# Token lookup for the first batch alone in the setup, and a last post stage with two banks and four slots

## The edit

In the setup the four steps of the trained-row lookup are done for the eight tiles of the first batch alone; the columns of the other seven batches are done in stage -1, at steps 0, 3, 6 and 9, with the conversion to integers at step 12. GpSimd no longer waits for the lookup and the stored adapted rows before its first gathers, only before the first overlay. In the last post stage (b == B) the tiles start every two steps from step 7 instead of every three from step 6; odd tiles transpose and multiply in the bank ps_x, even ones in ps_b; the skip takes turns in the four slots of emb, and h in q_h and xn, four slots together. The waits on the loads are split by slot. Left out below are places that only take the step, the bank or the slot from the new functions.

```diff
...
@@ -45,9 +45,9 @@
-def post_step(t):
-
-    return 6 + 3 * t
+def post_step(t, b):
+
+    return 7 + 2 * t if b == B else 6 + 3 * t
...
@@ -150,10 +150,22 @@
+        def post_bank(t, b):
+
+            return ps_x if b == B and t % 2 else ps_b
+
+        def h_rows(t, b):
+
+            return xn[:, t % 2, :] if b == B and t % 4 >= 2 else q_h[:, t % 2, :]
+
+        def xd_rows(t, b):
+
+            return emb[:, t % 4, :] if b == B else q_xd[:, 0, :]
+
         s_const, s_ids, s_stage, s_wload = sem("const_loaded"), sem("ids_loaded"), sem("table_built"), sem("weights_loaded")
         s_iota, s_zero, s_setup, s_split, s_wsplit = (
             sem("iota_done"), sem("zero_done"), sem("setup_done"), sem("split_done"), sem("wo_split"))
-        s_tm, s_ta = sem("table_mm"), sem("table_stored")
+        s_tm, s_ta, s_rows = sem("table_mm"), sem("table_stored"), sem("table_rows")
...
@@ -172,8 +184,8 @@
-        s_qh = [sem("post_h_even"), sem("post_h_odd")]
-        s_ql, s_qx = [sem("post_load_even"), sem("post_load_odd")], sem("post_load_xg")
+        s_qh = [sem(f"post_h{k}") for k in range(4)]
+        s_ql, s_qx = [sem("post_load_even"), sem("post_load_odd")], [sem(f"post_load_x{k}") for k in range(4)]
...
@@ -297,25 +309,34 @@
-                            if h == post_step(t) - 3:
+                            if h == post_step(t, b) - 3:
 
                                 wait(sp, s_xs[t % 2], 16 * (half + 1))
                                 wait(sp, s_gs[t % 2], 16 * (half + 1))
-                                wait(sp, s_yf, n)
+                                if b == B:
+                                    wait(sp, s_xn, TILES * B)
+                                    wait(sp, s_hs[t // 2 % 2], 32 * 2 * B)
+                                    wait(sp, s_yf, n - 3 if t >= 4 else 0)
+                                else:
+                                    wait(sp, s_yf, n)
                                 wait(sp, s_qt, n - 1)
-                                sp.dma_start(q_xd[:, 0, :], xd_dram[rows(b - 1, t), :]).then_inc(s_qx, 16)
+                                sp.dma_start(xd_rows(t, b), xd_dram[rows(b - 1, t), :]).then_inc(s_qx[t % 4], 16)
                                 sp.dma_start(q_gate[:, t % 2, :], gate_dram[rows(b - 1, t), :]).then_inc(s_ql[t % 2], 16)
-                            if h == post_step(t) - 1:
+                            if h == post_step(t, b) - 1:
                                 wait(sp, s_hs[t // 2 % 2], 32 * (2 * (b - 1) + t // 4 + 1))
-                                wait(sp, s_store[t % 2], 32 * half)
-                                sp.dma_start(q_h[:, t % 2, :], h0_dram[rows(b - 1, t), :]).then_inc(s_qh[t % 2], 16)
-                            if h == min(post_step(t) + 5, H - 1):
+                                if b == B and t >= 2:
+                                    wait(sp, s_xs[t % 2], 16 * 4 * B)
+                                    wait(sp, s_store[t % 2], 32 * (half - 1))
+                                else:
+                                    wait(sp, s_store[t % 2], 32 * half)
+                                sp.dma_start(h_rows(t, b), h0_dram[rows(b - 1, t), :]).then_inc(s_qh[t % 4], 16)
+                            if h == min(post_step(t, b) + 5, H - 1):
                                 if t == 0:
                                     wait(sp, s_fx, 16 * (b - 1))
                                 wait(sp, s_x2, n + 1)
                                 sp.dma_start(xs_dram[P * t:P * t + P, :], x2[:, t % 2, :]).then_inc(s_store[t % 2], 16)
                                 wait(sp, s_base, n + 1)
-                                sp.dma_start(out[rows(b - 1, t), :], q_h[:, t % 2, :]).then_inc(s_store[t % 2], 16)
+                                sp.dma_start(out[rows(b - 1, t), :], h_rows(t, b)).then_inc(s_store[t % 2], 16)
...
@@ -339,9 +360,6 @@
-            pool.wait_ge(s_setup, 3)
-            pool.wait_ge(s_stage, 1)
-            pool.wait_ge(s_ta, 16)
...
@@ -353,6 +371,11 @@
+                if b == 0 and p == 0:
+                    wait(pool, s_setup, 3)
+                    wait(pool, s_ta, 16)
+                if b == 1 and p == 0:
+                    wait(pool, s_rows, 5)
...
@@ -651,11 +674,13 @@
-                            if h == post_step(t):
+                            if h == post_step(t, b):
                                 wait(pe, s_yf, n + 1)
-                                wait(pe, s_h1, n)
+                                wait(pe, s_h1, n - 1 if b == B and t else n)
+                                if b == B:
+                                    wait(pe, s_xtl, TILES * B)
                                 for k in range(KC):
-                                    last = pe.transpose(ps_b[:, P * k:P * k + P], q_gate[:, t % 2, P * k:P * k + P], ident[:, :])
+                                    last = pe.transpose(post_bank(t, b)[:, P * k:P * k + P], q_gate[:, t % 2, P * k:P * k + P], ident[:, :])
...
@@ -762,14 +787,25 @@
-            eq = x[:, 0, :, :].rearrange("p a b -> p (a b)").rearrange("p (t j) -> p t j", j=TRAIN)
-            link(dve.tensor_tensor(eq, id_f[:, :].unsqueeze(2).broadcast_to([P, B * TILES, TRAIN]),
-                                   tr_f.unsqueeze(1).broadcast_to([P, B * TILES, TRAIN]), ALU.is_equal))
+            eq_all = x[:, 0, :, :].rearrange("p a b -> p (a b)").rearrange("p (t j) -> p t j", j=TRAIN)
+
+            def table_rows(step, done, lo, hi):
+
+                ids_f, eq, n = id_f[:, lo:hi], eq_all[:, lo:hi, :], hi - lo
+                if step == 0:
+                    done(dve.tensor_tensor(eq, ids_f.unsqueeze(2).broadcast_to([P, n, TRAIN]),
+                                           tr_f.unsqueeze(1).broadcast_to([P, n, TRAIN]), ALU.is_equal))
+                if step == 1:
+                    done(dve.tensor_tensor(eq, eq, wrap_ids.unsqueeze(1).broadcast_to([P, n, TRAIN]), ALU.mult))
+                if step == 2:
+                    done(dve.tensor_reduce(ids_f, eq, axis=AX.X, op=ALU.max))
+                if step == 3:
+                    done(dve.tensor_scalar(ids_f, ids_f, -1.0, float(TRAIN), ALU.mult, ALU.add))
+
             link(dve.tensor_scalar(wrap_ids, slot_iota[:, 0:TRAIN], -1.0, float(TRAIN), ALU.mult, ALU.add))
-            link(dve.tensor_tensor(eq, eq, wrap_ids.unsqueeze(1).broadcast_to([P, B * TILES, TRAIN]), ALU.mult))
-            link(dve.tensor_reduce(id_f[:, :], eq, axis=AX.X, op=ALU.max))
-            link(dve.tensor_scalar(id_f[:, :], id_f[:, :], -1.0, float(TRAIN), ALU.mult, ALU.add))
-            dve.tensor_copy(row_i[:, :], id_f[:, :]).then_inc(s_setup, 1)
+            for step in range(4):
+                table_rows(step, link, 0, TILES)
+            dve.tensor_copy(row_i[:, 0:TILES], id_f[:, 0:TILES]).then_inc(s_setup, 1)
...
@@ -991,6 +1027,11 @@
+                    if b == -1 and h % 3 == 0 and h < 12:
+                        table_rows(h // 3, lambda ins: ins.then_inc(s_rows, 1), TILES, B * TILES)
+                        dve.wait_ge(s_rows, h // 3 + 1)
+                    if b == -1 and h == 12:
+                        dve.tensor_copy(row_i[:, TILES:B * TILES], id_f[:, TILES:B * TILES]).then_inc(s_rows, 1)
...
```

More of the change, by code:

```diff
@@ L380, in one @@
                             half = 4 * (b - 1) + t // 2
-                            if h == post_step(t) - 2:
-                                wait(pool, s_qx, 16 * (n + 1))
+                            if h == post_step(t, b) - 2:
+                                wait(pool, s_qx[t % 4], 16 * (2 * (b - 1) + t // 4 + 1))
                                 wait(pool, s_yr, 2 * GROUPS * b - 1 + t // 4)
-                                g = q_xd[:, 0, :].rearrange("p (h d) -> p h d", d=HD)
+                                g = xd_rows(t, b).rearrange("p (h d) -> p h d", d=HD)
                                 pool.tensor_tensor(g, g, y[:, (b - 1) % 2, t, :].unsqueeze(2).broadcast_to([P, H, HD]),
@@ L389, in one @@
                                 wait(pool, s_ym, n + 1)
-                                pool.tensor_tensor(q_gate[:, t % 2, :], q_gate[:, t % 2, :], q_xd[:, 0, :],
+                                pool.tensor_tensor(q_gate[:, t % 2, :], q_gate[:, t % 2, :], xd_rows(t, b),
                                                    ALU.mult).then_inc(s_yf, 1)
-                            if h == min(post_step(t) + 5, H - 1):
+                            if h == min(post_step(t, b) + 5, H - 1):
                                 wait(pool, s_x2, n + 1)
-                                pool.tensor_tensor(q_h[:, t % 2, :], q_h[:, t % 2, :], x2[:, t % 2, :], ALU.add).then_inc(s_base, 1)
+                                pool.tensor_tensor(h_rows(t, b), h_rows(t, b), x2[:, t % 2, :], ALU.add).then_inc(s_base, 1)
                     if ffn and h == FX_STEP:
@@ L495, in one @@
                             n = TILES * (b - 1) + t
-                            if h == post_step(t):
+                            if h == post_step(t, b):
```

(24 more changed lines are left out.)

## The program it belongs to

```python
def tok(x, W, delta, token_indices):              # W 32000 x 512, 64 trained rows
    W_adapted = W.at[token_indices].add(delta.reshape(512, 64).T)
    return W_adapted[x]                           # x: 8 x 1024 ids

def attn(x, Wx, Wg, bg, Wo, A, Dp):               # 32 heads, 128 states
    ssm_params = x @ Wx
    B_ssm, C_ssm, delta_bias = ssm_params[..., :n], ssm_params[..., n:2*n], ssm_params[..., 2*n:]
    gate = sigmoid(x @ Wg + bg)
    delta = softplus(delta_bias[..., :, None] + B_ssm[..., None, :])
    # h_t = exp(delta_t * A) * h_{t-1} + delta_t**2, over 1024 tokens
    y = einsum('blhn,bln->blh', hs, C_ssm)
    yh = y[..., None] + xg * Dp[None, None, :, None]
    return (yh.reshape(b, l, dm) * gate) @ Wo

def ffn(x, Wr, br, W1, b1, W2, b2):
    weights, idx = top_k((x @ Wr + br)[..., 0], 128)
    out_l = gelu(x[idx] @ W1 + b1) @ W2 + b2      # 512 -> 2048 -> 512
    return x.at[idx].add(softmax(weights)[..., None] * out_l)

h = tok(x, ...)
h = h + attn(layernorm(h), ...)
h = h + ffn(layernorm(h), ...)
```

## Baseline

| | |
|---|---|
| median of three runs | 1770.01 us |
| profiled execution, its own time | 1770.37 us |
| its span in the profile | 1768.6 us |
| granted TensorE clock, mean | 0.857 |
| VectorE, ScalarE, TensorE, GpSimd busy | 79%, 76%, 76%, 36% |
| from 0 to 36 us: VectorE busy, DMA share | 27.68 us, 0.37 |
| from 1611 to 1682 us: TensorE busy, granted clock | 54.02 us, 0.92 |
| the same stretch: DMA share, GB/s | 0.62, 204 |
| from 1682 to 1713 and from 1713 to 1769 us: TensorE busy | 8.31 us, 35.08 us |

### Its profile

How to read it: one execution, slowest core, us unless ns; L and a number is a source line. 1 busy time by engine, 2 the same in 40 slices (tenths; PEclk the granted TensorE clock), 3 DMA queues, 4 the chain that set the end, 5 groups by cost and what they waited for, 6 DMA issues and landing times.

```text
span 1768.6 us, 25561 instructions
## 1 busy us (share of the span) xinstructions
PE 1339.9 (76%) x9282; PEld 932.7 (53%) x9282; DVE 1400.9 (79%) x2022; ACT 1351.4 (76%) x1921; POOL 640.3 (36%) x427
## 2 busy tenths in 40 slices
PE   1867758775798778896898778896898648847736
PEld 0645536553576446763676356753576336526424
DVE  6347778998997889888987989788987898794340
ACT  0479999998789878998799888997799869941201
POOL 3433115452343353444343543345433123222210
PEclk9988868997799978997799888997899768868958
DMA  3432113433245443654254433644265304443624
GB/s 121 131 97 72 43 43 114 141 122 134 82 131 175 153 139 100 199 158 136 78 183 159 161 125 96 197 155 138 67 214 159 116 30 150 161 131 125 203 83 137
DMA packets 140673, 228.06 MB, mean 129 GB/s; under 512 B 18240, under 2 KB 51520, under 8 KB 140516
## 3 DMA queue, kind: packets, MB, share of 16 engines
q1 hardware_dynamic: 128436, 205.02, 35.5%
q0 software_dynamic: 12080, 21.15, 4.6%
HBM read 156.74 MB, written 86.11 MB: 137 GB/s over the span
## 4 chain that ended last, share of the span: by engine, by line
DVE 32%; PE 29%; ACT 22%; issue 12%; DMA 3%; POOL 1%; SPq 0%; DVEq 0%; POOLq 0%; ACTq 0%
DVE states L880 12%; PE ps_t L587 5%; ACT u L472 5%; ACT u L431 5%; PE ps_b L587 4%; ACT states L426 4%; PE ps_f L723 3%; PE ps_p L587 3%; PE ps_z L606 3%; DVE one_hot L842 3%; PE ps_y L617 2%; DVE one_hot L839 2%; DVE picked L905 2%; PE ps_f L730 2%; ACT u L481 2%
## 5 line engine op out<-in xcount | busy, mean ns | idle before, releaser
L880 DVE TENSOR_TENSOR_SCAN states<-u,states 128x1024 f32<-128x1024 f32 x256 | 623.4, 2435 | 28.5 <-ACT u L431 28.3
L606 PE MATMUL ps_z<-db_parts,head_sel 64*128 64x512 f32 x512 | 145.2, 563 | 200.5 <-ACT u L472 168.2
L431 ACT ACTIVATE u<-u,a_t 128x1024 f32<-128x1024 f32 x256 | 293.3, 1146 | 0.3
L472 ACT ACTIVATE u<-ps_z 128x1024 f32<-128x1024 f32 x256 | 260.3, 1017 | 40.2 <-PE ps_z L606 40.0
L386 POOL TENSOR_TENSOR q_xd<-q_xd,y 128x512 f32<-128x512 f32 x64 | 101.2, 1581 | 491.5 <-DMA q_xd<-skip 454.9
L481 ACT ACTIVATE u<-u 128x1024 f32<-128x1024 f32 x256 | 270.1, 1055 | 0.3
L426 ACT ACTIVATE states<-u 128x1024 f32<-128x1024 f32 x256 | 270.3, 1056 | 0.0
L606 PEld LDWEIGHTS ps_z<-db_parts,head_sel 64*128 64x128 f32 x512 | 53.5, 206 | 294.9 <-ACT u L472 217.5
L617 PE MATMUL ps_y<-states,b_and_c 128*32 128x128 f32 x4096 | 166.8, 313 | 43.4 <-DVE picked L905 30.5
L376 POOL TENSOR_TENSOR xn<-xn,dp_row 128x512 f32<-128x512 f32 x64 | 97.0, 1515 | 253.1 <-PE ps_x L636 252.7
L617 PEld LDWEIGHTS ps_y<-states,b_and_c 128*32 128x32 f32 x4096 | 124.7, 124 | 90.5 <-issue 65.8
(11 more groups left out here) (167 smaller groups left out, 2873.6 us busy)
## 6 DMA issues: line engine op xcount, KB each, us to landing
ffn_w<-W SPq DMA_DIRECT2D x128, 512.0 KB, 5.0
embedded<-emb SPq DMA_DIRECT2D x64, 256.0 KB, 3.6
skip<-xn SPq DMA_DIRECT2D x64, 256.0 KB, 3.1
gates<-gate SPq DMA_DIRECT2D x64, 256.0 KB
q_xd<-skip SPq DMA_DIRECT2D x64, 256.0 KB, 3.7
q_gate<-gates SPq DMA_DIRECT2D x64, 256.0 KB, 4.5
q_h<-embedded SPq DMA_DIRECT2D x64, 256.0 KB, 2.8
normed<-x SPq DMA_DIRECT2D x64, 256.0 KB, 4.3
```

What stands on the lines that cost most here:

```text
L431: act.activation(u[:, i % RING, :], u[:, i % RING, :], ACT.Exp, scale=a_t[:, h:h + 1]).then_inc(s_a, 1)
L472: act.activation(now, z, ACT.Exp).then_inc(s_zr, 1)
L606: pe.matmul(ps_z[:, half, :], head_sel[low:low + 2 * H, h:h + 1].broadcast_to([2 * H, P]), db_parts[low:low + 2 * H, :], start=False, stop ...
L880: dve.tensor_tensor_scan(s, u[:, i % RING, :], s, 0.0, ALU.mult, ALU.add).then_inc(s_scan, 1)
```

## On the chip

Run time went down by 0.78%.

The changed kernel takes 1756.94 us, the median of five runs (1754.09 to 1757.6), against 1770.01 us before. The ratio is 0.9922, with a 95% interval of 0.9902 to 0.9942: 13 us less. The profiled execution took 1755.05 us, its span is 1753.3 us, 15.3 us under the span before, and its mean granted clock is 0.858.

A forecast was written before the change was run, and what follows sets the result against it. It took VectorE's lookup to bound the start and few slots the end, with TensorE setting the last post stage afterwards: 1770 - 2 (setup) - 11 (end) = 1757 us, range 1747 to 1765.

The forecast's parts named there:

- 11 us from the end: Last post stage: stretch of 71 us cut to about 60, and the last tile's normalisation leaves its tail; 11 us won.
- Four slots and two banks take stores and loads off this chain: Last batch's post tiles, 12.0 us each: extra slots and banks remove stores and loads, of up to 5.2 us, from the chain.
- The two-step pitch ends the tiles six steps earlier: Last post stage: tiles starting every two steps finish six steps sooner, leaving TensorE to set the stage.
- The losing case in the forecast: In-order waits hold up chunks as slots did, moved lookup delays its tiles 2 to 4 us: 1776 us; slower given 0.05.
- The stretch takes about 60 us, set by TensorE: Last post stage, 1611 to 1682 us: TensorE, 54 us busy in 71, becomes the limit; about 60 us.
- The ranking and last feed-forward are unchanged: After the last post stage: ranking and last feed-forward, some 87 us together, stay as they were.
- Net 2 us from the setup: Setup and next stage: 5 us won by the shorter lookup less 3 us shown by its moved part; 2 us.
- first term: Setup: shorter lookup passes start splits at about 19 us, first statistics at 30.5 or 31 instead of 36.1; 5 us won.
- second term: Next stage: of about 11.6 us of moved lookup, 3 us shows.
- Both places had been named: Next stage: the moved lookup's 3 us shows at the first tile and where the weight split of Wo meets it.

## Afterwards

### Why the prediction was right in size and direction, and wrong about the setup

**The main cause, shown.** The gain comes from the last post stage, and the larger part of it from two more buffers for h. Before, SyncE stood 14.2 us at h loads until an output store had landed and freed the slot, and the next tile's skip load, the weight loads and the next stores queued behind it. With four h slots alone, everything else as before, the kernel took 1760.17 us (ratio 0.9955, 0.9938 to 0.9972), and in this stage these waits and the output stores in the chain were gone. With the second bank and the four skip slots too it took 1758.97 us (0.9945), and with the two-step pitch on top, the setup still as before, 1753.67 us (0.9923), which is the whole change's ratio of 0.9922. With the new setup and the moved lookup alone it took 1771.87 us (1.0016).

**The forecast.** It said 1757 us, 2 us from the setup and 11 us from the end; 1756.94 us was measured. That the sum fits to a tenth of a microsecond is luck: the setup's missing 2 us and the ranking's unforeseen 2.15 us cancel.

**"Four slots and two banks take stores and loads off this chain": right, but too wide.** The h slots account for 0.0045 of the 0.0055 that slots and banks bring together; the difference is within the intervals. The h slots matter because they are what an output store reads and the next h load overwrites. The stores left the chain; the skip loads did not all leave it, as one of 6.30 and one of 2.75 us remain after the change.

**"The two-step pitch ends the tiles six steps earlier": right only on top of the slots.** There it is worth about 4 us (0.0022 of the ratio, in intervals that overlap). Alone, with the h load put behind the store that frees its slot, it cost 22 us (1791.67 us): output store 6.1 us, h load 2.7, sum and transposes 1.9, two chunks 4.9, and 0.9 us of SyncE, with the gaps between them 16.7 us a tile. The losing case in the forecast, in-order waits of the two-step schedule, is thus a real mechanism. The forecast let it take back the gain at the end and no more, and drew the 6 us by which that case ended above 1770 from the moved lookup; the waits alone can cost 22 us. In the whole change, which has the slots, that loss did not come.

**"The stretch takes about 60 us, set by TensorE": the size nearly right, the limit only partly.** The time from 1611 us to the closing product fell from 69.6 to 57.6 us. TensorE was busy for 48.4 of 57 us at a granted clock of 0.97, but the DMA share was 0.75, and the chain holds a skip load of 6.30 us and a weight load of 6.53 us. So the limit is shared between TensorE and loads. The stage as a whole gained 10.85 us against the 11 forecast.

**"The ranking and last feed-forward are unchanged": failed for the ranking, by 2.15 us.** (The last feed-forward took 1.11 us less, which is within its variation from trace to trace.) The ranking, the ordering of the last batch's tokens behind the last post stage, went from 31.51 to 29.36 us. Before, the last tile was normalised at the last step, so the product that opens the ranking ran beside GpSimd's addition for that tile and TensorE came to its work after 4.69 us of idling; these are instructions in order of time, before:

```profile
1679.67 1.77 POOL L394 TENSOR_TENSOR q_h<-q_h,x 128x512 f32<-128x512 f32 x1 [6.01 <-DVE x L984]
...
1680.61 1.91 DVE L892 TENSOR_TENSOR one_hot<-ident,logit 128x1024 f32<-128x1024 f32 x1
...
1682.57 2.08 PE L693 MATMUL ps_f<-one_hot,ones 128*128 128x512 f32 x2 [4.69 <-DVE one_hot L892]
```

and after:

```profile
1668.48 1.22 DVE L928 TENSOR_TENSOR one_hot<-ident,logit 128x1024 f32<-128x1024 f32 x1
...
1669.75 1.12 PE L718 MATMUL ps_f<-one_hot,ones 128*128 128x512 f32 x2 [2.44 <-DVE one_hot L928]
```

The same product takes 1.22 us instead of 1.91, the first broadcast on TensorE 1.12 instead of 2.08, at a granted clock of 1.00 instead of 0.50 (2.4 instead of 1.2 GHz), and the second 1.66 instead of 2.09. With the slots but the three-step pitch the ranking took 31.50 us, with the two-step pitch added 29.37, and with the two-step pitch without the slots 28.83: the pitch brings it. The Trainium skill, "SBUF — State Buffer", section "Who interferes with whom", says that a VectorE instruction with two SBUF inputs contends with a GpSimd instruction that reads SBUF; the 1.91 against 1.22 us agrees.

**"Net 2 us from the setup": failed.** Its first term, 5 us won, measured 4.25, because Wo landed 11.8 us after its issue and not 10.2. The forecast took this landing for fixed. It came after 11.7 to 12.1 us in all three kernels with the new setup and after 9.9 to 10.5 us in the five with the old one; that the earlier gathers, which now run beside it, take a part of the DMA engines is the likely reason, but no run separates it. Its second term, 3 us given back by the moved lookup, measured 4.6 us: from the first tile's normalisation to the last gate product of stage -1 the change takes 65.41 us, and the same kernel with the moved lookup left out 60.83 us. At the first tile, normalisation to subtraction takes 4.38 us (33.99 to 38.37) instead of 2.44: 1.9 us. From the second tile's subtraction to the third's takes 8.31 us instead of 7.24: 1.1 us, the reduction and the Wo copy together. Both places had been named, and together they cost the 3 us that were forecast. The step that failed here is a third cost, put at nothing: TensorE waited 1.81 us for the third tile's subtraction and then worked at a granted clock of 0.76, its products taking 2.94 and 3.42 us instead of 2.03 and 2.79: 1.5 us. The net of the setup is therefore about 0 us and not 2.

```profile
56.50:63.60 7.10, 6.83 (x26) 5.61 (x27) 3.56 (x5) 1.59 (x3) 4.42 (x3) 0.76 0.23 80
```

These are the windows of the whole change around those products; without the moved lookup TensorE had waited 0.83 us before the same products, and they ran at 1.00 in 54.1 to 59.3 us. That the longer wait is what lowered the clock is read from these two traces alone.

### What to carry to other kernels

Work moved out of a setup into the next stage is free only where the engine is off the chain for as long as one piece takes: of three 3.9 us passes, the one that fell while TensorE worked on the first tile's products cost nothing to be seen (9.44 us from the first subtraction to the second, against 9.38 without it), while the one right behind the first normalisation and the one that met a tile's statistics and a weight copy cost as much as the setup had won. When one engine issues loads and stores in order, a load that waits for a store to land holds all that is queued behind it, so give the buffer that is both loaded and stored its extra slots first. Here a tighter schedule was worth something only after that; before it, it turned the same wait into a longer round.

### What was not expected of the hardware

GpSimd's product of 128x512 elements took 3.60 us in the first tile of stage -1 after the change, against a median of 1.27 us. It started at 35.86 us, during VectorE's lookup pass (34.45 to 38.33 us), and ended 1.1 us behind it:

```profile
34.45 3.88 DVE L796 TENSOR_TENSOR states<-id_f,rank 128x3584 f32<-128x3584 f32 x1
...
35.86 3.60 POOL L399 TENSOR_TENSOR xn<-xn,dp_row 128x512 f32<-128x512 f32 x1 [1.21 <-PE ps_x L659]
```

That is as if it could not begin before VectorE was done. With the moved lookup left out the same product took 1.27 us. It is not always GpSimd that is held: beside the later pass wo_lo<-states,wo_hi on VectorE the third tile's product took 2.45 to 2.69 us in seven of the traces while VectorE took 2.28 to 2.29, but in the eighth, that of the slots at the three-step pitch, the product took 1.30 us and VectorE 3.99.

In the same way the indirect DMA issue for the trained rows took 5.19 us beside the 4.41 us lookup pass before, and 1.10 us beside the 0.72 us pass after. All five traces with the long pass have 5.18 or 5.19 us, and all three with the short one 1.10 or 1.11.
